# Attention: products and transposes of a shared PSUM bank moved behind the weighted sums

**Trace summary.** The page is one execution under the profiler, slowest core; times in us unless marked ns, Lnnn a source line. Parts: engine busy times, 40 slices in busy tenths (PEclk is TensorE's granted clock), DMA queues, the critical chain, the costliest instruction groups (busy, mean ns, idle before and its releaser), DMA issues. The chain is left out here.

```text
span 1269.5 us, 25576 instructions
## 1 busy us (share of the span) xinstructions
PE 1153.3 (91%) x7489; PEld 510.2 (40%) x7528; DVE 960.9 (76%) x2935; ACT 911.2 (72%) x1372; POOL 650.4 (51%) x1102
## 2 busy tenths in 40 slices
PE   4979999999999999996999578999989999999994
PEld 1222222222222222223666366777634344443432
DVE  5757888888888887775788986466467888888874
ACT  3968999999999999995566590555545666676564
POOL 4525666666666666343555330234134566666534
PEclk9989999999999999998999789999979999999998
DMA  5665555666666656504940021000000000000001
GB/s 152 138 124 105 106 116 113 114 116 115 112 114 112 121 113 112 110 15 118 236 142 0 1 79 55 1 1 0 1 1 1 9 18 8 17 8 17 16 11 33
DMA packets 71727, 88.31 MB, mean 70 GB/s; under 512 B 10368, under 2 KB 65190, under 8 KB 66022
## 3 DMA queue, kind: packets, MB, share of 16 engines
q1 hardware_dynamic: 69326, 85.81, 32.3%
q10 hardware_dynamic: 2296, 1.25, 0.4%
HBM read 63.83 MB, written 31.59 MB: 75 GB/s over the span
## 5 line engine op out<-in xcount | busy, mean ns | idle before, releaser
L644 ACT ACTIVATE a_probs<-a_S 128x1024 f32<-128x1024 f32 x512 | 494.9, 1033 | 42.2 <-DVE a_S L838 35.2
L838 DVE TENSOR_TENSOR a_S<-a_S,a_tables 128x256 f32<-128x256 f32 (+1 forms) x512 | 286.0, 561 | 107.0 <-PE a_S L673 101.3
L680 PE MATMUL a_O<-a_probs,a_V 128*32 128x512 f32 x2048 | 274.7, 608 | 1.7 <-ACT a_probs L644 0.2
L673 PE MATMUL a_S<-a_Qs,a_Ks 48*128 48x512 bf16 x1024 | 187.3, 388 | 12.5 <-issue 6.7
L673 PEld LDWEIGHTS a_S<-a_Qs,a_Ks 48*128 48x128 bf16 x1024 | 43.6, 93 | 250.7 <-ACT a_probs L644 196.5
L2418 ACT ACTIVATE e_hid<-e_H 128x512 f32<-128x512 f32 x128 | 69.4, 594 | 49.1 <-PE e_H L2526 49.1
L2107 ACT ACTIVATE g_hid<-g_H,w_b 128x512 f32<-128x512 f32 x64 | 44.0, 687 | 56.7 <-PE g_H L2139 56.7
L2524 PE MATMUL e_H<-e_gated,w_We 64*128 64x512 f32 x256 | 73.2, 648 | 1.2 <-ACT e_hid L2418 1.2
L246 POOL TENSOR_TENSOR after_rstd<-after_var,next_half 128x4 f32<-128x4 f32 x15 | 15.1, 1009 | 109.2 <-DVE after_var L206 109.2
L680 PEld LDWEIGHTS a_O<-a_probs,a_V 128*32 128x32 f32 x2048 | 40.4, 108 | 76.3 <-issue 68.9
L2535 PE MATMUL e_O<-e_hid,w_We 128*64 128x512 f32 x256 | 68.7, 609 | 0.4 <-ACT e_hid L2418 0.4
(11 more groups left out here) (449 smaller groups left out, 2444.3 us busy)
## 6 DMA issues: line engine op xcount, KB each, us to landing
a_parts_dram<-a_parts SPq DMA_DIRECT2D x62, 192.0 KB, 5.8
a_Qs<-a_parts_dram SPq DMA_DIRECT2D x60, 192.0 KB
m_taps_by_step<-h_taps SPq DMA_DIRECT2D x8, 1024.0 KB, 13.2
m_taps<-m_taps_by_step SPq DMA_DIRECT2D x8, 1024.0 KB, 5.0
a_Qs<-a_parts_dram SPq DMA_DIRECT2D x60, 128.0 KB
a_parts_dram<-w_first_parts SPq DMA_DIRECT2D x32, 192.0 KB, 5.3
a_Ks<-a_parts_dram SPq DMA_DIRECT2D x30, 192.0 KB
a_Qs<-a_parts_dram SPq DMA_DIRECT2D x68, 64.0 KB
```

Of the source, the lines that this page charges most:

```text
L644: act.activation(probs[n % KEPT][:], slot(t, n)[:], ACT.Exp).then_inc(exped, 1)
L673: mm = pe.matmul(slot(t, n)[:, par, :], Ks[p][rows, pr, kb * P:(kb + 1) * P], Qs[p][Q_OF(kb)][rows, pr, :], start=True, stop=True)
L680: mm = pe.matmul(O[VC * j:VC * (j + 1), :], V[q][:, kb, HG * g + j, :], probs[(2 * m + j // 2) % KEPT][:, j % 2, :], start=(m % FILL == 0) ...
L838: v.tensor_tensor(s[:, :, where], s[:, :, where], wide, ALU.mult).then_inc(corrected, 1)
```

**Starting point.**

| what | value |
|---|---|
| median of 3 runs | 1274.06 us (1273.99 to 1277.49) |
| the profiled execution, time / span | 1271.31 us / 1269.5 us |
| TensorE (PE) matmul busy over the span | 1153.3 us, 91% |
| VectorE (DVE) / ScalarE (ACT) busy | 960.9 us, 76% / 911.2 us, 72% |
| exponentials, 512 | 494.9 us busy |
| weighted sums, 2048 matmuls | 274.7 us busy |
| scores, 1024 matmuls | 187.3 us busy |

**Computes.**

```python
x = x + _layernorm(_L0_attn_ref(_layernorm(x, axis=-1), Wq, Wk, Wv, Wo, W_down_kv, W_up_k, W_up_v))
# inside _L0_attn_ref, per batch:
q, k, v = x @ Wq, x @ Wk, x @ Wv
latent_kv = (k + v) @ W_down_kv
k_rec, v_rec = latent_kv @ W_up_k, latent_kv @ W_up_v
scores = clip(qh @ kh^T * scale) * decay        # decay = exp(-1e-4 * |i - j|)
attn = softmax(scores)
out = (attn @ vh, heads joined) @ Wo
```

**Modification.** The steps at which TensorE issues M's work move to even n, so that each stands directly behind a group of weighted sums; a step number of 32 now means step 0 of the next batch. VectorE's steps move along, and so do some of its steps of the norms. The branches of the emitting loop are rewritten and keep the matmuls' shapes. The scores of an odd step and of the even step behind it then stand next to each other.

```diff
@@ -364,14 +364,14 @@
         SPREADS = 16 * 2 * len(RUNS)
 
         FIRST = dict(xT=1, q=2, v=3, xT1=4, q1=5, k1=6)
-        LAST_TURNS = dict(OT1=((6,), (7, 8, 8)), headsT=((9,), (10,)), rows=((11, 12), (13,)), OT0=((21,), (22, 23, 23)))
-        TURNS = dict(v=((3, 5), (6,)), xT=((7,), (8,)), q=((11, 13), (14, 15)), OT1=((16,), (17, 18, 19)),
-                     k=((20, 21), (22,)), headsT=((23,), (24,)), rows=((27, 29), (30,)), OT0=((31,), (32, 33, 34)))
-        FIRST_TURNS = dict(v=((3, 5), (6,)), xT=((18,), (19,)), q=((20, 22), (23, 24)), k=((26, 28), (30,)),
-                           OT0=((31,), (32, 33, 34)))
-        SECOND_TURNS = dict(v=((3, 5), (6,)), OT1=((8,), (9, 10, 11)), headsT=((12,), (14,)), xT=((15,), (16,)),
-                            q=((18, 20), (22, 23)), rows=((24, 25), (26,)), k=((27, 29), (30,)),
-                            OT0=((31,), (32, 33, 34)))
+        LAST_TURNS = dict(OT1=((6,), (7, 8, 8)), headsT=((10,), (11,)), rows=((12, 14), (15,)), OT0=((22,), (23, 24, 24)))
+        TURNS = dict(v=((4, 6), (7,)), xT=((8,), (9,)), q=((10, 12), (14, 15)), OT1=((16,), (17, 18, 19)),
+                     k=((20, 22), (23,)), headsT=((24,), (25,)), rows=((28, 30), (31,)), OT0=((32,), (33, 34, 35)))
+        FIRST_TURNS = dict(v=((4, 6), (7,)), xT=((18,), (19,)), q=((20, 22), (23, 24)), k=((26, 28), (30,)),
+                           OT0=((32,), (33, 34, 35)))
+        SECOND_TURNS = dict(v=((4, 6), (7,)), OT1=((8,), (9, 10, 11)), headsT=((12,), (14,)), xT=((16,), (17,)),
+                            q=((18, 20), (22, 23)), rows=((24, 26), (27,)), k=((28, 30), (31,)),
+                            OT0=((32,), (33, 34, 35)))
 
         def turns(t):
             if t < 2:
@@ -380,12 +380,12 @@
                 return LAST_TURNS
             return {name: at for name, at in TURNS.items() if t < B - 2 or name not in ("xT", "q", "k")}
 
-        USE, PE_STEPS, DVE_STEPS = {}, [{} for _ in range(B)], {}
+        USE, PE_STEPS, DVE_STEPS = {}, {}, {}
         for t in range(B):
             for name, (pe_at, dve_at) in turns(t).items():
                 USE[t, name] = len(FIRST) + len(USE) + 1
                 for k, n in enumerate(pe_at):
-                    PE_STEPS[t].setdefault(n, []).append((name, k))
+                    PE_STEPS.setdefault((t + n // TILES, n % TILES), []).append((t, name, k))
                 for k, n in enumerate(dve_at):
                     DVE_STEPS.setdefault((t + n // TILES, n % TILES), []).append((t, name, k))
         END = {name: len(FIRST) + len(USE) + k + 1 for k, name in enumerate(("OT1", "headsT", "rows"))}
@@ -700,13 +700,6 @@
                 for c in some:
                     mm = pe.matmul(M[:, tile_of(core, c)], lhsT[:, tile_of(core, c)], w[:], start=True, stop=True)
                 return mm
-
-            def begin_M(n, emit):
-                pe.wait_ge(m_free, n)
-                emit()
-
-            def end_M(emit):
-                emit().then_inc(m_full, 1)
 
             LEFT, RIGHT = range(NT // 2), range(NT // 2, NT)
 
@@ -771,33 +764,33 @@
                             weighted(m, p)
                         elif not first:
                             weighted(SUMS + m, 1 - p)
-                    for step in PE_STEPS[t].get(n, ()):
-                        if step == ("v", 0):
-                            begin_M(at("v"), lambda: rows(xnT, core.Wvr, LEFT))
-                        if step == ("v", 1):
-                            end_M(lambda: rows(xnT, core.Wvr, RIGHT))
-                        if step == ("OT1", 0):
-                            out_T(t * HALVES - 1, at("OT1"))
-                        if step == ("headsT", 0):
-                            use_M(at("headsT"), lambda: tiles_T(heads_out))
-                        if step == ("rows", 0):
-                            if t == 1:
+                    for b, name, k in PE_STEPS.get((t, n), ()):
+                        at, some = USE[b, name], (LEFT, RIGHT)[k]
+                        if k == 0:
+                            pe.wait_ge(m_free, at)
+                        if name == "v":
+                            mm = rows(xnT, core.Wvr, some)
+                        if name == "OT1":
+                            pe.wait_ge(o_free, b * HALVES)
+                            mm = columns_T(Osb)
+                        if name == "headsT":
+                            mm = tiles_T(heads_out)
+                        if name == "rows":
+                            if b == 1 and k == 0:
                                 pe.wait_ge(const, 32)
-                            begin_M(at("rows"), lambda: rows(heads_outT, core.Wo, LEFT))
-                        if step == ("rows", 1):
-                            end_M(lambda: rows(heads_outT, core.Wo, RIGHT))
-                        if step == ("xT", 0):
-                            x_T(t + 2, at("xT"))
-                        if step == ("q", 0):
-                            begin_M(at("q"), lambda: columns(core.Wq, LEFT))
-                        if step == ("q", 1):
-                            end_M(lambda: columns(core.Wq, RIGHT))
-                        if step == ("k", 0):
-                            begin_M(at("k"), lambda: columns(core.Wkr, LEFT))
-                        if step == ("k", 1):
-                            end_M(lambda: columns(core.Wkr, RIGHT))
-                        if step == ("OT0", 0):
-                            out_T(t * HALVES, at("OT0"))
+                            mm = rows(heads_outT, core.Wo, some)
+                        if name == "xT":
+                            pe.wait_ge(xn_done, b + 3)
+                            mm = tiles_T(xn)
+                        if name == "q":
+                            mm = columns(core.Wq, some)
+                        if name == "k":
+                            mm = columns(core.Wkr, some)
+                        if name == "OT0":
+                            pe.wait_ge(o_free, b * HALVES + 1)
+                            mm = columns_T(Osb)
+                        if k == 1 or name not in ("v", "rows", "q", "k"):
+                            mm.then_inc(m_full, 1)
 
             batches(body)
             def turn_weights(k):
@@ -1020,22 +1013,22 @@
                             op.then_inc(out_norm.steps, 1)
                     if n in (9, 10, 11) and t >= 2:
                         out_norm.small_step(v, t - 2, n - 9, p=p)
-                    if n in (13, 14) and not more:
-                        op = statistics(t - 1, n - 13, USE[t, "rows"])
-                        if n == 14:
+                    if n in (16, 17) and not more:
+                        op = statistics(t - 1, n - 16, USE[t, "rows"])
+                        if n == 17:
                             op.then_inc(out_norm.steps, 1)
-                    if n in (15, 16, 17) and not more:
-                        out_norm.small_step(v, t - 1, n - 15, p=1 - p)
+                    if n in (18, 19, 20) and not more:
+                        out_norm.small_step(v, t - 1, n - 18, p=1 - p)
                     if n in (12, 13) and t < B - 3:
                         if n == 12:
                             v.wait_ge(later[1 - p], (t - p) * 8 + 32)
                         joined.half_stats(v, t + 3, X[:, t + 3], n - 12)
                     if n in (16, 20, 21) and t < B - 3:
                         joined.small_step(v, t + 3, (16, 20, 21).index(n), core.in_mean, p=1 - p)
-                    if n in (23, 25) and t >= 2:
-                        if n == 23:
+                    if n in (22, 24) and t >= 2:
+                        if n == 22:
                             out_norm.wait_added(v, t - 2)
-                        next_norm.half_stats(v, t - 2, X[:, t - 2], (n - 23) // 2)
+                        next_norm.half_stats(v, t - 2, X[:, t - 2], (n - 22) // 2)
                     if n in (26, 27, 28) and t >= 2:
                         next_norm.small_step(v, t - 2, n - 26, core.xmean, p=p)
```

**Outcome.** The edit hardly moved the run time (+0.49%).

The kernel after takes 1279.08 us (median of 15 runs, 1275.16 to 1284.06) beside 1274.06 us before (15 runs, 1270.35 to 1277.49): the ratio is 1.0049, with a 95% interval of 1.0033 to 1.0065. The change made the kernel 0.5% slower.

A forecast was written before the change was run, and what follows sets the result against it. TensorE was taken to bound the steady batches, busy 32.55 of 33.00 us. Saving 1.4 us and giving back 0.9 us leaves 0.5 us a batch, 7 us over 14 batches, so 1267 us, range 1256 to 1279 us.

The forecast's parts named there:

- the ring: The three score slots on TensorE: a pair's second score needs an exponential that has had little time, read as 0.17 us.
- TensorE sets the pace: In the steady batches TensorE was taken as the limit, busy 32.55 us of a 33.00 us window.
- the new order saves 1.4 us of its work a batch: On TensorE, ten moved steps, three of them narrow, save 10 x 0.10 + 3 x 0.12 = 1.4 us a batch.
- Five or six of sixteen pairs give back 0.17 us each: In each batch, late second scores in these pairs return 0.9 us of the saving, leaving 0.5 us.
- The strongest way to the slow side: Twelve of sixteen pairs wait 0.17 us, 2.0 us against 1.4 us gained, giving 1283 us; chance of slower 0.21.

**Why the prediction was wrong.**

The forecast was 1267 us, 0.5% faster; the kernel came out 0.5% slower, at 1279.08 us.

A block here is the stretch from the start of one group of weighted sums to the next, named by its tile step; a batch has 16. The main cause: with the scores in pairs, the second score of a pair has little time for the exponential three tiles back, so delays on VectorE and ScalarE that used to cost nothing become waits of TensorE. In a steady batch TensorE's own work fell by 1.49 us and its waits rose by 2.14 us, from 0.86 to 3.00 us, so the batch went from 33.50 to 34.15 us. A third of the new waits, 0.74 us, goes with VectorE operations with two SBUF inputs, such as a norm's subtraction on four elements, that often end only with the GpSimd operation beside them: with these made memsets the new order's batch fell by 1.10 us to 33.05 us, the old order's by 0.36 us to 33.14 us, and the loss was gone. (The memsets also take some work off VectorE, which no run separates from the waits.) The other two thirds, 1.4 us, are waits mainly for exponentials of the ring and for the evacuation of the sums, ScalarE's copy of finished weighted sums out of their bank.

- *TensorE sets the pace, and the new order saves 1.4 us of its work a batch.* The saving is right: a wide product's block went from 2.28 to 2.18 us, a narrow one's from 2.21 to 1.96 us where nothing waits, 1.49 us over ten moved steps. That it sets the pace held for the old order, with 0.86 us of waits in a batch, and no longer for the new one.
- *Five or six of sixteen pairs give back 0.17 us each, 0.9 us a batch.* This is the step that failed. The waits given back were 2.14 us, and the price came from another wait. I took the 0.17 us from one pair of batch 1 and read it as a second score that waits for its exponential. But the two scores of that pair ran back to back (0.62 us busy, from 94.41 us on); what came late was the group of weighted sums behind them, at 95.13 us, which waited for ScalarE's evacuation to end at 95.07 us:

```profile
94.48 0.59 ACT L637 ACTIVATE a_Osb<-a_O 128x512 f32<-128x512 f32 x1
```

So no row of the forecast held the price of the ring. The blocks without a product are the ones that suffer most from the ring: in blocks 14 and 26 the pair comes right behind the group and the second score waits 0.43 and 0.24 us. In the old order most scores stood apart, and the view of TensorE's waits shows none for an exponential between 180 and 500 us. A third such block, at step 2, is 0.40 us late for ScalarE's evacuation, which in one batch ends at 354.14 us, 0.05 us before the group starts at 354.19 us; the second score there is late too. The old order had a product in that block, and lost 0.05 us there.

- *VectorE, busy 27.91 of 33 us, was left out of the sum.* That was a second gap in the reasoning, worth 0.74 of the 2.14 us. The longest wait of all, 0.71 us at step 28, began with a VectorE subtraction that took 1.11 us instead of 0.15 us; the score correction behind it began only as it ended. It took 0.71 us in the old order too, at no cost, since no score waited on the correction behind it. In the one batch where it took 0.15 us in the new order, the block at step 28 took 2.18 instead of 2.89 us. Moving this one step by one tile brought the batch to 33.80 us; the kernel's 1276.98 us is, by the intervals, not clear of the 1279.08 us.
- *The strongest way to the slow side: the ring makes twelve pairs wait, 0.65 us more a batch, 1283 us.* The loss per batch was just that, 0.65 us, but by luck: not twelve equal waits, but six blocks carry 2.6 of the 3.0 us, and part of that is VectorE behind GpSimd. The kernel lost 5 us and not 9: only nine of the batches lose the full 0.65 us, and near the end of the last one the profile is 6.0 us behind.

That the exponential carries its part shows where it was halved: the block at step 14 fell from 1.96 to 1.60 us and the one at step 26 from 1.77 to 1.54 us. Yet the batch only fell to 33.55 us, as TensorE then waited for VectorE at the transposes of the joined heads (block 24: 2.97 us). With both the memsets and the halved exponentials the batch took 32.20 us, below the 32.64 us of the old order without any wait. Not tried: a fourth score slot, a place of the norm's steps where GpSimd idles, the old order with both edits, and the new order with VectorE's steps of the norms left where they were, since the change moved some of them too.

**What to carry to other kernels.**

Grouping like work on the busiest engine saves its switches, but it also bunches its requests to the engines behind it; before counting the saving, read from the timeline how late the result that the second of a pair needs is today, and what stands ahead of it in each in-order queue. A tiny operation can be the one that matters: look for small instructions whose duration differs from call to call, and at what ends at the same moment on another engine. A delay that costs nothing in one order, as the subtraction of 0.71 us did in the old order here, can cost in full in another. And before a gap in a timeline is used as a price, look up what ended it: a late group of matmuls can wait for something else than the instruction in front of it.

**What was not expected of the hardware.**

A VectorE subtraction on 128x4 elements with both inputs in SBUF took 0.15 us in a pause of GpSimd, and 1.11 us when it began 0.08 us behind a 1.17 us GpSimd subtraction; memsets in its place took 0.06 us. A narrow float32 product (four column groups) starts 0.88 us after a group of weighted sums of the same column groups, a bfloat16 score, a transpose or a full-width product 1.00 us after it, and the second score of a pair adds 0.22 us (0.61 us busy less 0.39) where a lone one takes 0.32 us until the next instruction.

The Trainium skill, "TensorEngine Tiling (Array Packing)", section "Key Properties", says that a change of the tiling mode drains TensorE; the direction of those differences, 0.12 and 0.10 us, agrees with it, though no run here separates the drain from other costs of a change.
